# First experts of a two-layer transformer: written-out batches, masks two ahead, normalisation moved to ScalarE, sum to VectorE, the next layer prepared in parts

## The chip, the cores and the metric

The kernel runs on one core of a Trainium2 chip. The metric is the device time of one execution in microseconds (us), as the median of several runs. The engines are TensorE (PE; its weight loads are shown apart as PEld), VectorE (DVE), ScalarE (ACT), GpSimd (POOL), and SyncE (SP), which here only issues DMAs.

## The reference

Two transformer layers act on x of 8 batches x 256 tokens x 128 channels. Each layer normalises x, scales and shifts it by a modulation vector of the batch, runs attention with 16 heads, adds the gated result to x, normalises and modulates again, runs a mixture of experts and adds that, gated. Layer 0's attention is a difference of two softmaxes; layer 1's has a low-rank key and value path and multiplies the clipped scores by a decay matrix. Layer 0's experts, around which the change lies:

```python
scores = softmax(x @ wg + bg)                      # 16 experts, width 32 each
mask = one_hot(top_k(scores, 2)).sum(-2)
route = scores*mask / ((scores*mask).sum(0) + 1e-6) * B
_, seq_ids = top_k(route transposed to (E, B, S), S // 2)   # 128 of 256 tokens per expert and batch
xg = x[b_idx, seq_ids]
out = gelu(xg @ w1 + b1) @ w2 + b2
z = x + zeros.at[b_idx, seq_ids].add(out)
return (z - mean(z)) / sqrt(var(z) + 1e-5) * gamma + beta
```

Layer 1's experts are a shared expert and 8 routed ones of width 256, two per token, computed for all tokens and weighted.

## The kernel before

Every engine has its own instruction list; semaphores connect them. Batches are the unit of work: T = 256 tokens, in NT = 2 tiles of 128. The order on each engine is written by hand. Eight PSUM banks are shared out by stage: in layer 0's experts `ps_a` and `ps_b` (banks 0 to 3) hold masks, `ps_pv` (banks 4, 5) the sums z. In layer 1 `ps_a` holds scores, `ps_b` turned exponentials, `ps_pv` the products with v, and `ps_m` (banks 6, 7) everything small.

Layer 0's attention (`body`) ends near 255 us of the trace. Its last batches share their time with the routing (`choose`, `exp_logits`) and with the first hidden layer of the experts (`hidden` on PE, `gelu` on ACT), which is computed densely for all tokens. Then DVE picks the top 128 of 256 tokens for each of 128 (batch, expert) rows in 16 rounds (lines 1133 to 1137), and writes the selection as `selb` and `sel` (lines 1138, 1139). In the meantime PE runs the remaining hidden matmuls and then 34 filler matmuls (`keep_warm`), and ACT spreads the identity matrix for the masks (`spreading`).

The experts of batch b (`experts0`) are: PE spreads the selection over the hidden rows (`mask`, four bf16 matmuls, one batch ahead); DVE multiplies the hidden values by it (`mask_hidden`); PE sums, for each tile of tokens, four products with w2, the selected biases b2 and, last, the residual h2 by the identity (ACT copies it to `h2c` first); DVE takes mean and variance (bn_stats, bn_aggr); POOL takes the inverse deviation (an addition and a power); DVE normalises out of PSUM (`zn`); POOL multiplies by gamma, adds beta and adds into `x_all` (lines 626, 629, 632). `over_pairs` runs the first four batches in a hardware loop over pairs and writes the last four out. With each of these four goes a part of `body1(-1)`, the preparation of layer 1's first batch: ticks 0 and 1, 2 and 3, 4 and 5, and 6 to 15. Those hold: statistics of x (tick 0), the normalisation (2), its transposition on PE (4), the modulation on ACT (5), q and k on PE (6), their high halves on ACT (7), their low halves on DVE (8), after which SP loads `stack1` (`load_stack1`, 16 DMAs), and v (11, 12).

Then `run_loop` runs `body1` for layer 1's batches: 16 heads a batch, one per tick. For each head PE computes scores, DVE clips them (L1196), POOL multiplies by the decay (L655), DVE takes the maximum two ticks later (L1203), ACT the exponential (L830) one tick later, PE turns it (L1587), ACT copies it (L839), and PE multiplies by v (L1598) for four heads together. Weights w1 of layer 1's experts are split into high and low halves (`w1s`): ACT copies the high half at the start of layer 1 (`w1_high`, L908), after all of x is done, and DVE subtracts it for the low half between batch 0 and batch 1 (`w1_low`, L1251). PE waits for all of `zn` before the first scores.

## Time and profile before

| | |
|---|---|
| runs | 729.7, 724.03, 728.58 us; median 728.58 |
| profiled execution | 719.15 us, its span 717.4 us |
| mean granted clock of TensorE | 0.946 of 2.4 GHz |
| busy | PE 626.1, PEld 403.0, DVE 502.4, ACT 464.5, POOL 340.1 us |
| layer 0's attention and routing | up to about 286 us |
| layer 0's experts | about 286 to 332 us |
| layer 1's attention | about 332 to 570 us |
| layer 1's experts | to the end |

Times in rows are microseconds from the start of the span. A clock of 1.00 is 2.4 GHz, 0.50 is 1.2 GHz. An fp32 matmul of the kernel shows as two matmul instructions in the trace, a bf16 one as one.

### The profile page before, as it was taken

What the parts mean: (1) busy time and instruction counts of PE and PEld (TensorE: products, weight loads), DVE (VectorE), ACT (ScalarE), POOL (GpSimd) and SP (SyncE); (2) the same over time, 40 slices, a digit from 0 to 9 for tenths busy, and PEclk for the clock granted to TensorE, in tenths of its full rate; (3) what the DMA queues carried; (4) which work ended last, traced back from release to release, by engine and by line L of the source; (5) the groups of instructions that cost most, each with busy time, mean ns of one, the idle gap of its engine ahead of it and who ended that gap; (6) DMA issues with size and microseconds to landing.
All of it is one profiled execution on the core that took longest, in us unless ns stands there. A gap on an engine that the chain in (4) does not pass through costs nothing.

```text
span 717.4 us, 14931 instructions
## 1 busy us (share of the span) xinstructions
PE 626.1 (87%) x5061; PEld 403.0 (56%) x5062; DVE 502.4 (70%) x1211; ACT 464.5 (65%) x982; POOL 340.1 (47%) x567
## 2 busy tenths in 40 slices
PE   4789899898899988866989889889898799999996
PEld 2444444444444533755656556556565566988885
DVE  3668988988989468564778988988987221754456
ACT  2158888888888775013878889889899667033320
POOL 4253656766764510465657877877787100000000
PEclk9859999999999999995879999999999889999999
DMA  8313413422422000002102012012010000000000
GB/s 328 93 26 96 104 45 91 116 48 76 117 52 71 26 1 0 1 0 59 44 16 61 23 37 60 16 46 60 16 45 2 0 1 1 8 9 16 8 8 15
DMA packets 20301, 33.08 MB, mean 46 GB/s; under 512 B 4778, under 2 KB 12371, under 8 KB 20100
## 3 DMA queue, kind: packets, MB, share of 16 engines
q1 hardware_dynamic: 20196, 32.12, 16.5%
q8 instruction: 41, 0.67, 0.4%
q14 instruction: 32, 0.26, 0.1%
q0 software_dynamic: 32, 0.02, 0.0%
HBM read 8.95 MB, written 1.07 MB: 14 GB/s over the span
## 4 chain that ended last, share of the span: by engine, by line
PE 53%; DVE 19%; ACT 14%; issue 9%; POOL 4%; DMA 0%; DVEq 0%; POOLq 0%; ACTq 0%; SPq 0%
PE bank L1715 9%; PE bank L1660 7%; DVE negmax L984 7%; PE bank L1391 6%; PE bank L1370 5%; PE bank L1587 4%; ACT prob L830 4%; PE bank L1417 3%; PE bank L1598 3%; PE bank L1577 3%; DVE negmax L1203 2%; ACT hid L887 2%; PE bank L1406 2%; ACT probt L839 2%; DVE clip L1196 2%
## 5 line engine op out<-in xcount | busy, mean ns | idle before, releaser
L984 DVE TENSOR_REDUCE negmax<-bank 128x2 f32<-128x512 f32 x256 | 164.4, 686 | 29.0 <-PE bank L1370 27.7
L655 POOL TENSOR_TENSOR dec<-clip,w_late 128x512 f32<-128x512 f32 x128 | 139.2, 1094 | 49.8 <-DVE clip L1196 41.2
L697 ACT ACTIVATE probs<-bank 128x512 f32<-128x512 f32 x256 | 138.8, 595 | 34.9 <-PE bank L1377 33.8
L830 ACT ACTIVATE prob<-dec,negmax 128x256 f32<-128x256 f32 x256 | 116.6, 511 | 16.4 <-DVE negmax L1203 15.4
L1196 DVE TENSOR_SCALAR clip<-bank 128x512 f32<-128x512 f32 x128 | 87.1, 680 | 32.0 <-PE bank L1577 30.0
L1587 PE MATMUL bank<-w_early,prob 128*128 128x128 f32 x512 | 86.8, 294 | 14.8 <-ACT prob L830 14.5
L887 ACT ACTIVATE hid<-bank,w_late 128x512 f32<-128x512 f32 x72 | 49.4, 687 | 66.8 <-PE bank L1660 65.7
L1391 PE MATMUL bank<-probs,v 128*32 128x256 f32 x1024 | 83.4, 398 | 6.7 <-ACT ot L703 6.4
L1203 DVE TENSOR_REDUCE negmax<-dec 128x2 f32<-128x512 f32 x128 | 86.3, 675 | 0.0
L1370 PEld LDWEIGHTS bank<-stack 32*128 32x128 f32 x512 | 41.5, 194 | 72.9 <-DVE negmax L984 57.7
L839 ACT ACTIVATE probt<-bank 128x512 f32<-128x512 f32 x128 | 75.8, 593 | 10.1 <-PE bank L1587 10.0
L1370 PE MATMUL bank<-stack 32*128 32x256 f32 x512 | 68.1, 342 | 16.0 <-DVE negmax L984 14.8
L1587 PEld LDWEIGHTS bank<-w_early,prob 128*128 128x128 f32 x512 | 55.5, 144 | 35.6 <-ACT prob L830 23.1
L1577 PE MATMUL bank<-stack 32*128 32x256 f32 x256 | 66.1, 341 | 5.6 <-DVE clip L1196 2.9
L1715 PE MATMUL bank<-w_late,hid 128*128 128x128 f32 x576 | 67.6, 275 | 0.8 <-ACT hid L887 0.8
L1715 PEld LDWEIGHTS bank<-w_late,hid 128*128 128x128 f32 x576 | 66.1, 191 | 2.6 <-ACT hid L887 1.2
L1377 PE MATMUL bank<-stack 32*128 32x256 f32 x512 | 66.3, 336 | 0.1
L1660 PE MATMUL bank<-stack,w1s 128*128 128x512 f32 x216 | 64.3, 437 | 1.7 <-ACT hid L887 0.3
L1577 PEld LDWEIGHTS bank<-stack 32*128 32x128 f32 x256 | 39.2, 192 | 33.8 <-issue 20.0
L1660 PEld LDWEIGHTS bank<-stack,w1s 128*128 128x128 f32 x216 | 38.8, 201 | 24.0 <-ACT hid L887 17.5
L1310 DVE SCALAR_TENSOR_TENSOR acc<-bank,w,acc 128x128 f32<-128x128 f32 x112 | 39.3, 351 | 4.0
L1377 PEld LDWEIGHTS bank<-stack 32*128 32x128 f32 x512 | 39.5, 188 | 3.9 <-ACT probs L697 3.1
(225 smaller groups left out, 904.1 us busy)
## 6 DMA issues: line engine op xcount, KB each, us to landing
stack<-hl SPq DMA_DIRECT2D x96, 128.0 KB
stack<-hl SPq DMA_DIRECT2D x128, 64.0 KB, 2.1
w_late<-in_late SPq DMA_DIRECT2D x1, 3379.0 KB, 15.0
tabs<-table_rows SPq DMA_DIRECT2D x8, 256.0 KB, 3.2
tabs<-table_rows SPq DMA_DIRECT2D x8, 128.0 KB, 3.4
out<-x_all SPq DMA_DIRECT2D x8, 128.0 KB, 1.9
w_early<-in_early SPq DMA_DIRECT2D x1, 960.0 KB, 5.9
x_all<-in_x SPq DMA_DIRECT2D x1, 896.0 KB, 7.2
```

What stands on the lines that cost most here:

```text
L655: gp.tensor_tensor(dec[:, u % 4, :], clip[:, u % 2, :], wl("decay"), ALU.mult).then_inc(c_mul, 1)
L697: nc.scalar.activation(probs[:, r % 2, j, :], ps_t[n % 3][:, :], ACT.Exp, scale=SCALE0).then_inc(s_exp, 1)
L830: ins = nc.scalar.activation(prob1[:, h % 2, t * T:(t + 1) * T], dec[:, h % 4, t * T:(t + 1) * T], ACT.Exp, bias=negmax1[:, h % 4, t:t + 1])
L984: nc.vector.tensor_reduce(negmax[:, g, w, :, j], ps_s[n % 3][:, :].rearrange("p (t k) -> p t k", t=NT), AX.X, ALU.max, negate=True).then_i ...
L1196: nc.vector.tensor_scalar(clip[:, u % 2, :], ps_a[u % 2][:, :], -CLAMP / SCALE1, CLAMP / SCALE1, ALU.max, ALU.min).then_inc(c_clip, 1)
L1370: ins = mm(ps_s[(n + i) % 3][:, half_a], stack[rows, ka % SLOTS, 0, w, tok], stack[rows, ka % SLOTS, 1, w, :], start=True, stop=True)
L1377: ins = mm(ps_t[(mm_ + i) % 3][:, half_a], stack[rows, kb % SLOTS, 1, w, tok], stack[rows, kb % SLOTS, 0, w, :], start=True, stop=True)
L1391: ins = mm(ps_o[32 * j:32 * j + 32, w * T:(w + 1) * T], v32[:, t, J * g + j, :], probs[:, r % 2, j, t * T:(t + 1) * T], start=(t == 0), st ...
L1577: ins = mm(ps_a[h % 2][:, t * T:(t + 1) * T], stack1[rows_j, g, 0, t * 128:(t + 1) * 128], stack1[rows_j, g, 1, :], start=True, stop=True)
L1587: ins = nc.tensor.transpose(ps_b[h % 2][:, k * T + t * 128:k * T + (t + 1) * 128], prob1[:, h % 2, t * T + k * 128:t * T + (k + 1) * 128], ...
L1660: ins = mm(ps_b[n % 2][:, :], w1s[:, wp, cols], h4s[:, q % 2, xp, :], start=(wp + xp == 0), stop=(wp == 1))
L1715: mm(o, hid[:, q % 2, f, tok], wl("w2b", f * C, C), start=(f % 2 == 0), stop=(f % 2 == 1 and f >= 2))
```

## The change

The first experts run as a written-out sequence of eight batches on every engine (`over_pairs` is gone). Masks are made two batches ahead. The sums z use banks in the order 4, 5, 7, 6, 4, 5, 7, 4 (`ps_z`). The residual opens the accumulation in place of closing it, straight from `h2t`; for four batches it is opened before the filler matmuls, for the other four when the bank's earlier z has been normalised. POOL also computes minus mean times inverse deviation (`znm`), and ACT normalises out of PSUM (`z_normalise`). POOL multiplies by gamma and adds beta one batch behind (`z_affine`), and DVE adds into `x_all` two batches behind (`z_into_x`). Layer 1's preparation is cut in five: ticks 0 and 1 with batch 3, 2 and 3 with 4, 4 and 5 with 5, 6 to 8 with 6, 9 to 15 with 7. The wait for the last normalisations moves from the first scores to the first product with v. w1's high half is copied on ACT right after the spreading, its low half is subtracted on POOL in nine pieces before the first batch. In the routing the first exponential and the load of the GELU table change places with other ACT work, one hidden matmul moves behind the transpose of the routes, and there are 30 filler matmuls in place of 34.

```diff
-HIDDEN_AHEAD = 9
+HIDDEN_AHEAD = 8
...
-TOPK_WARM = 34
+TOPK_WARM = 30
+RESIDUAL_AHEAD = 4
...
+        ps_z = [banks[i][:, 0:T] for i in (4, 5, 7, 6, 4, 5, 7, 4)]
...
-        def over_pairs(eng, body, ahead):
-            with eng.Fori(0, B // 2 - 2) as pair:
-                for i in range(2):
-                    body(2 * pair + i, i)
-            for b in range(B - 4, B):
-                ahead(-1, [range(0, 2), range(2, 4), range(4, 6), range(6, H)][b - (B - 4)])
-                body(b, b % 2, last=(b == B - 1))
+        ahead = {3: range(0, 2), 4: range(2, 4), 5: range(4, 6), 6: range(6, 9), 7: range(9, H)}
         def ge(eng, s, value, least=1):
...
             gp.wait_ge(s_x0, 16)
             run_loop(gp, body, blocks_in, past=2, first=rows_out)
-            def experts0(b, i, last=False):
+            def z_inverse(b):
+                i = b % 2
                 gp.wait_ge(s_zmv, b + 1)
                 gp.tensor_tensor(zrs[:, i, :], zmv[:, i, :, 1], eps_c[:, :], ALU.add).then_inc(s_zeps, 1)
+                gp.tensor_tensor(znm[:, i, :], zmv[:, i, :, 0], minus[:, :], ALU.mult)
                 gp.wait_ge(s_zeps, b + 1)
                 gp.tensor_tensor(zrs[:, i, :], zrs[:, i, :], half[:, :], ALU.pow).then_inc(s_zrs, 1)
-                gp.wait_ge(s_zn, b + 3)
+                gp.wait_ge(s_zrs, b + 1)
+                gp.tensor_tensor(znm[:, i, :], znm[:, i, :], zrs[:, i, :], ALU.mult).then_inc(s_znm, 1)
+            def z_affine(b):
+                i = b % 2
+                gp.wait_ge(s_zn, b + 1)
                 gp.tensor_tensor(zg[:, i, :, :], zn[:, i, :, :], tabs[:, ds(b), 2, :].broadcast_to([128, NT, C]),
                                  ALU.mult).then_inc(s_zg, 1)
                 gp.wait_ge(s_zg, b + 1)
+                ge(gp, s_zx, b - 1)
                 gp.tensor_tensor(zb[:, i, :, :], zg[:, i, :, :], tabs[:, ds(b), 3, :].broadcast_to([128, NT, C]),
                                  ALU.add).then_inc(s_zb, 1)
-                gp.wait_ge(s_zb, b + 1)
-                gp.tensor_tensor(x_all[:, ds(NT * b, NT), :], x_all[:, ds(NT * b, NT), :], zb[:, i, :, :],
-                                 ALU.add).then_inc(s_zx, 1)
             def inverse_std1(i, b):
...
-            over_pairs(gp, experts0, body1)
+            def w1_low():
+                gp.wait_ge(f_w1h, 1)
+                for f in range(0, NF1, 2):
+                    cols = slice(f * 128, f * 128 + 256)
+                    ins = gp.tensor_tensor(w1s[:, 1, cols], wl("w1b")[:, cols], w1s[:, 0, cols].bitcast(F32), ALU.subtract)
+                ins.then_inc(f_w1l, 1)
+            gp.memset(minus[:, :], -1.0).then_inc(s_setg, 1)
+            w1_low()
+            gp.wait_ge(s_setg, 5)
+            for b in range(B):
+                body1(-1, ahead.get(b, ()))
+                z_inverse(b)
+                if b >= 1:
+                    z_affine(b - 1)
+            z_affine(B - 1)
...
                     pb, poff, pr, half_t = pv_step(b, p)
                     if half_t == 1 and pr % 2 == 1 and has(b, poff):
                         copy_pv(pb, pr // 2)
-                    if b == B and p == 10:
+                    if b == B and p == 8:
                         exp_logits(0, EARLY_TILES, 1)
+                    if b == B and p == 12:
                         table_for(ACT.Gelu)
                     if b == B + 1 and p == 13:
                         table_for(ACT.Exp)
...
-            def copy_h2(b, i):
-                nc.scalar.activation(h2c[:, i, :], h2t[:, ds(T * b, T)], ACT.Copy).then_inc(s_h2c, 1)
-            def experts0(b, i, last=False):
-                if not last:
-                    act.wait_ge(s_zn, b + 2)
-                    copy_h2(b + 1, 1 - i)
+            def w1_high():
+                act.wait_ge(s_rt, 1)
+                nc.scalar.activation(w1s[:, 0, :], wl("w1b"), ACT.Copy).then_inc(f_w1h, 1)
+            w1_high()
+            table_for(ACT.Exp)
             def body1(b, ticks=range(H)):
...
-            act.wait_ge(s_h2, B)
-            copy_h2(0, 0)
-            over_pairs(act, experts0, body1)
-            def w1_high():
-                act.wait_ge(s_zx, B)
-                nc.scalar.activation(w1s[:, 0, :], wl("w1b"), ACT.Copy).then_inc(f_w1h, 1)
-            run_loop(act, body1, past=2, first=w1_high, started=True, last=before_last1)
+            def z_normalise(b):
+                i = b % 2
+                act.wait_ge(s_znm, b + 1)
+                ge(act, s_zg, b - 1)
+                for t in range(NT):
+                    ins = nc.scalar.activation(zn[:, i, t, :], ps_z[b][:, t * C:(t + 1) * C], ACT.Identity,
+                                               scale=zrs[:, i, t:t + 1], bias=znm[:, i, t:t + 1])
+                ins.then_inc(s_zn, 1)
+            for b in range(B):
+                body1(-1, ahead.get(b, ()))
+                z_normalise(b)
+            run_loop(act, body1, past=2, started=True, last=before_last1)
...
-            def mask_hidden(b, i):
+            def mask_hidden(b):
+                i = b % 2
...
                                                   ALU.mult)
                 ins.then_inc(s_hm, 1)
-            def experts0(b, i, last=False):
-                if not last:
-                    mask_hidden(b + 1, 1 - i)
+            def z_moments(b):
+                i = b % 2
                 dve.wait_ge(s_z, b + 1)
                 for t in range(NT):
-                    ins = nc.vector.bn_stats(zst[:, i, t, :], ps_pv[i][:, t * C:(t + 1) * C])
+                    ins = nc.vector.bn_stats(zst[:, i, t, :], ps_z[b][:, t * C:(t + 1) * C])
                 ins.then_inc(s_zst, 1)
                 dve.wait_ge(s_zst, b + 1)
+                ge(dve, s_znm, b - 1)
                 hold(dve)
                 for t in range(NT):
                     ins = nc.vector.bn_aggr(zmv[:, i, t, :], zst[:, i, t, :])
                 ins.then_inc(s_zmv, 1)
-                dve.wait_ge(s_zrs, b + 1)
-                for t in range(NT):
-                    ins = nc.vector.tensor_scalar(zn[:, i, t, :], ps_pv[i][:, t * C:(t + 1) * C],
-                                                  zmv[:, i, t, 0:1], zrs[:, i, t:t + 1], ALU.subtract, ALU.mult)
-                ins.then_inc(s_zn, 1)
+            def z_into_x(b):
+                dve.wait_ge(s_zb, b + 1)
+                nc.vector.tensor_tensor(x_all[:, ds(NT * b, NT), :], x_all[:, ds(NT * b, NT), :], zb[:, b % 2, :, :],
+                                        ALU.add).then_inc(s_zx, 1)
             dve.wait_ge(s_ge, 16)
-            nc.vector.memset(spare[:, 0:1], 0.0).then_inc(s_zn, 2)
-            mask_hidden(0, 0)
+            mask_hidden(0)
+            mask_hidden(1)
             def ln_stats1(i, b):
                 for t in range(NT):
...
-            over_pairs(dve, experts0, body1)
+            for b in range(B):
+                body1(-1, ahead.get(b, ()))
+                z_moments(b)
+                if b + 2 < B:
+                    mask_hidden(b + 2)
+                if b >= 2:
+                    z_into_x(b - 2)
+            z_into_x(B - 2)
+            z_into_x(B - 1)
             def low1(q):
...
-            def w1_low():
-                dve.wait_ge(f_w1h, 1)
-                nc.vector.tensor_tensor(w1s[:, 1, :], wl("w1b"), w1s[:, 0, :].bitcast(F32),
-                                        ALU.subtract).then_inc(f_w1l, 1)
-            run_loop(dve, body1, past=2, aside=w1_low, started=True, last=before_last1)
+            run_loop(dve, body1, past=2, started=True, last=before_last1)
...
                 ins = nc.tensor.transpose(ps_a[1][:, t * 128:(t + 1) * 128],
                                           rt[:, t, :, :].rearrange("p b e -> p (b e)"), ident)
             ins.then_inc(s_rt, 1)
+            def residual(b):
+                for t in range(NT):
+                    mm(ps_z[b][:, t * C:(t + 1) * C], h2t[:, T * b + t * 128:T * b + (t + 1) * 128], ident,
+                       start=(t == 0), stop=False)
             for n in range(HIDDEN_AHEAD, 16):
                 hidden(n)
+            pe.wait_ge(s_ot, 4 * B)
+            for b in range(RESIDUAL_AHEAD):
+                residual(b)
             for _ in range(TOPK_WARM):
-                keep_warm(ps_m[0], 512)
+                keep_warm(ps_a[0], 512)
             pe.wait_ge(s_ge, 16)
             pe.wait_ge(s_gs, 2)
             pe.wait_ge(s_r, ROUTE_STEPS + 2 * (T // 16) + 2)
             pe.wait_ge(s_ot, 4 * B)
-            def mask(b, i):
+            def mask(b):
+                i = b % 2
                 for f in range(NF0):
                     ins = mm([ps_a, ps_b][i][f // 2][:, f % 2 * T:(f % 2 + 1) * T],
-                             spread[:, ds((E0 * b + 4 * f) * F0, 128)], selb[:, :], start=True, stop=True)
+                             spread[:, (E0 * b + 4 * f) * F0:(E0 * b + 4 * f) * F0 + 128], selb[:, :], start=True, stop=True)
                 ins.then_inc(s_mask, 1)
-            def experts0(b, i, last=False):
-                if not last:
-                    mask(b + 1, 1 - i)
+            def experts0(b):
+                i = b % 2
                 pe.wait_ge(s_hm, b + 1)
-                pe.wait_ge(s_h2c, b + 1)
-                pe.wait_ge(s_zn, b + 1)
+                if b >= RESIDUAL_AHEAD:
+                    pe.wait_ge(s_zn, [1, 2, 3, 5][b - RESIDUAL_AHEAD])
+                    residual(b)
                 for t in range(NT):
-                    o = ps_pv[i][:, t * C:(t + 1) * C]
+                    o = ps_z[b][:, t * C:(t + 1) * C]
+                    tok = slice(t * 128, (t + 1) * 128)
                     for f in range(NF0):
-                        mm(o, hm[:, i, f, t * 128:(t + 1) * 128], wl("w2", f * C, C), start=(f == 0), stop=False)
-                    mm(o, sel[:, t * 128:(t + 1) * 128], b2m[:, ds(b), :].rearrange("p a c -> p (a c)"),
-                       start=False, stop=False)
-                    ins = mm(o, h2c[:, i, t * 128:(t + 1) * 128], ident, start=False, stop=True)
+                        mm(o, hm[:, i, f, tok], wl("w2", f * C, C), start=False, stop=False)
+                    ins = mm(o, sel[:, tok], b2m[:, b, :], start=False, stop=(t == NT - 1))
                 ins.then_inc(s_z, 1)
+                if b + 2 < B:
+                    mask(b + 2)
             def scores1(b, h):
                 n, g, j = 16 * b + h, h // 4, h % 4
...
             def pv1(b, r):
...
+                if b == 0 and r == 0:
+                    pe.wait_ge(s_zn, B)
...
-            mask(0, 0)
-            over_pairs(pe, experts0, body1)
-            pe.wait_ge(s_zn, B + 2)
+            mask(0)
+            mask(1)
+            for b in range(B):
+                if b == 5:
+                    pe.wait_ge(s_zn, 4)
+                body1(-1, ahead.get(b, ()))
+                experts0(b)
```

## Rows read from the trace of the kernel before

**Rows 1.** The page, granted clock in 40 slices of the span, in tenths.
```profile
PEclk9859999999999999995879999999999889999999
```

**Rows 2.** Timeline, end of the selection and first batch: start, us, engine, line, operation.
```profile
276.44 3.61 ACT L802 ACTIVATE spread<-w_early 128x4096 bf16<-128x4096 f32 x1
...
285.10 0.29 DVE L1138 TENSOR_SCALAR selb<-route 128x256 bf16<-128x256 f32 x1
...
292.57 0.49 DVE L1154 BATCH_NORM_STATS2 zst<-bank 128x6 f32<-128x128 f32 x2 [3.47 <-PE bank L1566]
```

**Rows 3.** Timeline, one batch of the loop over pairs.
```profile
300.86 1.16 PE L1563 MATMUL bank<-w_late,hm 128*128 128x128 f32 x8 [1.07 <-DVE hm L1144]
...
302.31 0.19 POOL L622 TENSOR_TENSOR zrs<-zmv,eps_c 128x2 f32<-128x2 f32 x1
...
302.59 0.70 POOL L624 TENSOR_TENSOR zrs<-zrs,half 128x2 f32<-128x2 f32 x1
...
303.64 0.60 PE L1550 MATMUL bank<-selb,spread 128*128 128x256 bf16 x4
303.97 1.27 DVE L1144 TENSOR_TENSOR hm<-h,bank 128x512 f32<-128x512 f32 x2
...
304.24 0.72 POOL L626 TENSOR_TENSOR zg<-zn,tabs 128x256 f32<-128x256 f32 x1 [0.95 <-DVE zn L1163]
305.15 0.72 POOL L629 TENSOR_TENSOR zb<-zg,tabs 128x256 f32<-128x256 f32 x1 [0.19 <-POOL zg L626]
...
306.75 0.19 POOL L622 TENSOR_TENSOR zrs<-zmv,eps_c 128x2 f32<-128x2 f32 x1
```

**Rows 4.** Windows: length, busy PE, PEld, DVE, ACT, POOL, PEclk, DMA share, GB/s.
```profile
288.00:292.00 4.00, 4.00 (x21) 4.00 (x22) 1.10 (x2) 0.00 (x0) 0.00 (x0) 0.57 0.02 4
...
312.00:316.00 4.00, 2.21 (x18) 1.71 (x17) 2.87 (x7) 0.98 (x2) 2.92 (x6) 1.00 0.00 0
...
324.00:328.00 4.00, 4.00 (x21) 4.00 (x21) 0.00 (x0) 0.38 (x1) 0.93 (x2) 0.50 0.32 76
...
364.60:377.20 12.60, 12.23 (x57) 7.98 (x57) 8.12 (x14) 9.20 (x21) 7.53 (x10) 0.59 0.00 0
```

**Rows 5.** Timeline, last batch of the experts and first head of layer 1.
```profile
329.64 0.49 DVE L1154 BATCH_NORM_STATS2 zst<-bank 128x6 f32<-128x128 f32 x2 [6.38 <-PE bank L1566]
...
330.50 0.20 POOL L622 TENSOR_TENSOR zrs<-zmv,eps_c 128x2 f32<-128x2 f32 x1 [5.49 <-DVE zmv L1159]
...
332.83 0.69 DVE L1196 TENSOR_SCALAR clip<-bank 128x512 f32<-128x512 f32 x1 [0.59 <-PE bank L1577]
...
334.60 1.09 POOL L655 TENSOR_TENSOR dec<-clip,w_late 128x512 f32<-128x512 f32 x1
334.68 2.12 ACT L908 ACTIVATE w1s<-w_late 128x2304 fp32r<-128x2304 f32 x1 [9.72 <-POOL x_all L632]
...
336.40 0.68 DVE L1203 TENSOR_REDUCE negmax<-dec 128x2 f32<-128x512 f32 x1
...
338.11 0.91 ACT L830 ACTIVATE prob<-dec,negmax 128x256 f32<-128x256 f32 x2
```

**Rows 6.** Timeline of SP and DVE: stack load, equal steps of batches 0 to 2.
```profile
323.29 3.16 SPq L471 DMA_DIRECT2D stack<-hl  x4
...
349.01 0.75 DVE L1221 TENSOR_TENSOR hl<-bank,hl 128x256 fp32r<-128x256 f32 x2
...
359.38 3.07 DVE L1251 TENSOR_TENSOR w1s<-w_late,w1s 128x2304 fp32r<-128x2304 f32 x1
...
379.65 0.75 DVE L1221 TENSOR_TENSOR hl<-bank,hl 128x256 fp32r<-128x256 f32 x2
...
406.33 0.74 DVE L1221 TENSOR_TENSOR hl<-bank,hl 128x256 fp32r<-128x256 f32 x2
```

**Rows 7.** Instructions on the tile x_all: ns min/median/max, first and last start.
```profile
L1186 DVE TENSOR_SCALAR xn<-x_all,meanvar,rstd x32: 333/342/1125, 313.8 to 568.4; 128x128 f32<-128x128 f32 x32
...
L1063 DVE TENSOR_TENSOR x_all<-x_all,ob x1: 424/424/424, 259.9 to 259.9; 128x256 f32<-128x256 f32 x1
```

More of the change, by code:

```diff
@@ L133, in build @@
         eps_c = sb("eps_c", [128, NT])
+        minus = sb("minus", [128, NT])
         spare = sb("spare", [128, 256])
@@ L232, in build @@
         hm = sb("hm", [128, 2, NF0, T])
-        h2c = sb("h2c", [128, 2, T])
         zn = sb("zn", [128, 2, NT, C])
@@ L239, in build @@
         zrs = sb("zrs", [128, 2, NT])
+        znm = sb("znm", [128, 2, NT])
         s_b2 = sem("b2_loaded")
@@ L252, in build @@
         s_zst, s_zmv, s_zeps, s_zrs, s_zn = (sem(f"z_{n}") for n in ("stats", "meanvar", "eps", "rstd", "normal"))
-        s_h2c = sem("h2_copied")
+        s_znm = sem("z_negative_mean")
         s_zg, s_zb, s_zx = sem("z_gamma"), sem("z_beta"), sem("z_added")
```

## The prediction

> **What bounds the kernel now.** I read the page first, for where TensorE (PE) loses its clock: in the row of slices PEclk falls below 9 in the middle of the span, just where the first layer's experts and the start of the second layer lie [rows 1]. Then the timeline of that stretch. The experts run from about 288 to 330 us, one batch after another, and their steady period is 4.44 us (302.31 to 306.75). PE does a batch in 24 instructions, 2.78 us (300.86 to 303.64), and waits 1.07 us for DVE's masked hidden values. What fills the period is a ring: POOL's inverse deviation, DVE's normalisation, DVE's next mask, and POOL's three 0.72 us operations that stand ahead of the next inverse deviation [rows 3]. So POOL and the order of the ring bound this stage, not PE. The last batch pays more: the next layer's projections, stack load and v are all ahead of it, PE falls to half clock (0.50 between 324 and 328), and its sum is ready only at 329.64 [rows 4, 5]. Layer 1's first clip starts at 332.83, its first exponential at 338.11; ScalarE (ACT) copies w1's high half for 2.12 us and then reloads a function table [rows 5]. Later one 3.07 us DVE instruction, w1's low half at 359.38, stands between two heads [rows 6], and a stretch of 12.6 us at clock 0.59 follows [rows 4].
>
> Each fp32 matmul shows as two matmul instructions, so I count instructions: 20 per batch without the residual product, 24 with it, 0.116 us each at full clock (2.78/24).
>
> **The change, part by part.**
>
> *Before the experts.* The early exponential, and the GELU table load, trade places with copies; such a load fills most of the 1.31 us between the end of ACT's w1 copy (336.80) and the first exponential [rows 5]. The transpose of the routes goes ahead of one hidden matmul. PE and ACT have hidden layers and GELUs to do there in any case, so I take 0, with ends of 0.3 us lost and 1.3 us gained. Four residuals (16 instructions, 1.9 us) replace four filler matmuls while PE waits for the top-k: 0.
>
> *w1's halves, early.* ACT finishes the spreading copy at 280.05 [rows 2]; the 2.12 us copy then ends near 282.2, and a table load follows in idle time. POOL starts nine pieces of 256 columns there, at least 0.72 us each by its other 256-column operations [rows 3], until 289 or later. POOL has nothing else to do until the first moments, but DVE's two selections run at 285.10 and just after [rows 2], beside these pieces. An SBUF-to-SBUF tensor_scalar of DVE took 0.33 us at best and 1.13 us at worst [rows 7], and where I looked the long ones lay beside POOL's decay products. So each may lose between 0 and 0.8 us, both 0 to 1.6; I take 0.7, half a POOL piece per selection. It is on the path.
>
> The Trainium skill, "SBUF — State Buffer", section "Who interferes with whom", says that DVE and POOL share a port pair under an exclusive lock, and that the later instruction waits for the whole of the earlier. By it the two selections would lose up to 1.4 us, and the sum below would be 15.1. The long tensor_scalar rows agree with it.
>
> *The experts.* Before, the first batch's sum is read at 292.57 [rows 2] at a clock of 0.57 [rows 4]. PE's idle time before it stays, so the low clock stays; four instructions fewer take off 0.5, the selections add 0.7: z(0) at 292.7. From there PE no longer waits for the ring, because a mask is written two batches ahead and there are four banks for z. A mask costs about 0.5 us (four bf16 matmuls, 0.60 with the overlap of their ends [rows 3]). Batches 1 to 3: 0.5 + 2.32 each, z(3) at 301.1; batch 4 with residual: 0.5 + 2.78, 304.4. DVE per batch: moments 0.9 (329.64 to POOL's start at 330.50 [rows 5]), mask 1.27 [rows 3], sum 0.42 [rows 7] = 2.6, just inside PE's 2.8.
>
> POOL per batch: two small operations and the power, 0.28 + 0.2 + 0.70, the last product 0.2, then 0.72 + 0.19 + 0.72 = 3.05 us [rows 3], for the sum is gone to DVE and one product is new. It runs from 296.4 (z(1) + 0.9): iteration 1 ends at 299.45, 2 at 302.5. Batch 3 begins with layer 1's inverse deviation (1.0), so its own is ready at 304.9 and ACT's two normalisations at 305.9; ACT's pair of twice that width takes 0.91 [rows 5]. Batch 5 on PE waits for this (bank 6 must be empty before layer 1's x is transposed there): a new stall of 1.0 us, since PE is free at 304.9. Behind it: transposes 0.4 and the batch 2.78, z(5) at 309.1. Batch 6: mask 0.5, q and k 0.95, 2.78: 313.3. Batch 7: v 0.5, 2.78: 316.6. POOL ends iteration 6 at 317.25, waits for z(7)'s moments (317.5), ends 7 at 320.55 and the last affine at 322.2. DVE must add z(6) and z(7) into x before it may clip, 0.42 more: the first clip starts at 322.8. That tail, 6.2 us from z to clip, is longer than before (3.2). Gain: 332.83 - 322.8 = 10.0 us.
>
> *The layer's inputs in parts.* Low parts of q and k are ready about z(5) + 0.5 + 0.95 + 0.8 (ACT) + 0.75 (DVE) = 312.1. The SP queue's first four transfers took 3.16 us [rows 6], so heads 0 to 3 are there at 315.3, ahead of z(7). Even one batch later they would come before the first clip, which is the cover. Scores 0 and 1 then lie waiting in their banks.
>
> *Start of layer 1.* Clip to exponential took 5.28 us: POOL was busy with x until 334.60, ACT until 338.11 although the maximum was there at 337.08 [rows 5]. Now clip 0.7, decay 1.1, third clip 0.7, maximum 0.7 and the hand-overs give about 3.5. Gain 1.8. The low clock of this start is left as it is: PE will have waited about 5 us for the clip.
>
> *DVE without w1's low half.* Equal steps of successive batches are at 349.01, 379.65 and 406.33: 30.64 us with the long instruction, 26.68 without, though the second has more side work [rows 6]. Gain 4.0, between 3.07 (only the instruction) and 4.3.
>
> Sum: 10.0 + 1.8 + 4.0 = 15.8 us. The profiled execution took 719.15 us (span 717.4), so it would take 703.4. It is 9.4 us below the median of the timed runs, 728.58, which run from 724.03 to 729.7; taking the same gain from the median gives 712.8.
>
> **Rivals.** (A) *POOL and DVE block each other.* The eight sums and POOL's products both read SBUF. What speaks for it is the 1.13 us tensor_scalar [rows 7]; against it, that no row shows a two-input DVE sum beside POOL: the one of 0.42 us [rows 7] met an idle POOL. If each POOL iteration grows from 3.05 to between 3.5 and 3.9 us, seven of them are 3.2 to 6 us, of which POOL's waits in the forecast (0.4, 1.15, 0.25) take 1.8; with 0.9 more for the selections the gain is 2.3 to 5.1 us less, 715 to 718. The rule of the skill named above gives this case.
>
> (B) *Slower: PE's clock stays at 1.2 GHz through the experts.* The place is the first batch, which starts at 0.57; it decides if the clock is not back by batch 1. The stage has 176 matmul instructions of batches and 14 of the next layer at 0.232, and 24 mask instructions at 0.22: 49.4 us in place of 28.6. The 20.8 us more leave 5.0 us lost, 733.6. Against it: the clock was 1.00 between 312 and 316 with PE busy only 2.21 of 4 us [rows 4], and PE will be busier than that.
>
> (C) *Faster: the clock is up at layer 1's start*, because PE is ready earlier. About 12 us there run at half clock as they do after w1's low half; at most half of it, 6 us, would go: 707. Against it is the wait for the first clip.
>
> (D) *It moves the wait only.* If the sums of z(6) and z(7) came so late that DVE's first clip stayed at 332, only w1's part and the head would remain, 5.8 us, 722.8: no change that can be told.
>
> **How the numbers follow.** Forecast 0.60 (own range 708 to 718), A 0.20, C 0.08, B 0.06, D 0.06. Predicted time 713. The range begins at 704 (C with the lower end of the runs) and ends at 722 (A with the spread of the runs, 4 us). About 1% (7.3 us) is what a measurement can tell: faster means below 721.3. Faster 0.82 (the forecast but for a little, A, C), same 0.12 (D and the upper ends), slower 0.06 (B).
>
> **What would show it.** Right: PE's batches about 2.8 us apart from z(1) to z(4); first clip near 323; PE's clock 1.00 through the experts and no fall after layer 1's first batch; equal steps of batches 0 and 1 some 26.5 us apart. Wrong: POOL iterations over 3.4 us; DVE sums over 0.6 us; selections over 0.6 us each; a clock under 0.9 between the first batch and the last; the first stack load landing after z(7).

## The result, and the profile after

The changed kernel took 703.12 us (median of 4 executions, 698.51 to 703.89), the kernel before beside it 726.31 us (4 executions, 723.81 to 729.7, three of them those that the forecast started from): ratio 0.9665, 95% interval 0.96 to 0.9729. Ratios leave out executions that lie over 1.5% above the fastest of the same kernel, so a ratio can differ from that of two medians. The forecast was 713 with a range of 704 to 722. The direction was right; the time lies 0.9 us below the range. The profiled execution took 702.83 us (span 701.0), where the forecast's sum for the profiled execution said 703.4.

The granted clock over the span, from the page of the changed kernel, answers to [rows 1]; the gap in the middle (5, 8, 7 between 323 and 377 us) has become one slice of 6 (315 to 333), with an 8 before it and an 8 later.

```profile
PEclk9859999999999999896998999999999989999999
```

The timeline of the changed kernel from the selections to layer 1's third batch (start, us, engine, line, operation) answers to [rows 2, 3, 5, 6]. Its first rows: POOL's nine pieces start on the end of ACT's copy and lie beside both selections, which take 0.82 and 0.69 us in place of 0.29.

```profile
278.84 2.11 ACT L832 ACTIVATE w1s<-w_late 128x2304 fp32r<-128x2304 f32 x1
...
281.03 6.29 POOL L687 TENSOR_TENSOR w1s<-w_late,w1s 128x256 fp32r<-128x256 f32 x9 [20.86 <-ACT w1s L832]
...
283.13 0.82 DVE L1159 TENSOR_SCALAR selb<-route 128x256 bf16<-128x256 f32 x1
283.99 0.69 DVE L1160 TENSOR_SCALAR sel<-route 128x256 f32<-128x256 f32 x1
...
291.69 0.50 DVE L1175 BATCH_NORM_STATS2 zst<-bank 128x6 f32<-128x128 f32 x2 [3.53 <-PE bank L1600]
...
298.45 0.20 POOL L618 TENSOR_TENSOR zrs<-zmv,eps_c 128x2 f32<-128x2 f32 x1
...
299.42 0.42 DVE L1186 TENSOR_TENSOR x_all<-x_all,zb 128x256 f32<-128x256 f32 x1
...
300.56 0.46 DVE L1175 BATCH_NORM_STATS2 zst<-bank 128x6 f32<-128x128 f32 x2
...
303.34 0.49 DVE L1175 BATCH_NORM_STATS2 zst<-bank 128x6 f32<-128x128 f32 x2
...
304.79 0.44 PE L1436 MATMUL bank<-w_early,xn 128*128 128x128 f32 x2 [1.05 <-ACT zn L923]
...
315.94 0.50 DVE L1175 BATCH_NORM_STATS2 zst<-bank 128x6 f32<-128x128 f32 x2 [2.49 <-PE bank L1600]
...
316.68 0.50 PE L1612 MATMUL bank<-stack 32*128 32x256 f32 x4 [0.77 <-DMA stack<-hl]
...
319.69 0.93 DVE L1186 TENSOR_TENSOR x_all<-x_all,zb 128x256 f32<-128x256 f32 x1 [2.65 <-POOL zb L632]
...
321.23 0.42 DVE L1186 TENSOR_TENSOR x_all<-x_all,zb 128x256 f32<-128x256 f32 x1 [0.62 <-POOL zb L632]
321.57 0.68 DVE L1217 TENSOR_SCALAR clip<-bank 128x512 f32<-128x512 f32 x1
...
322.31 0.79 PE L1612 MATMUL bank<-stack 32*128 32x256 f32 x2 [5.13 <-DVE clip L1217]
...
324.85 0.91 ACT L846 ACTIVATE prob<-dec,negmax 128x256 f32<-128x256 f32 x2 [5.84 <-DVE negmax L1224]
...
336.31 0.74 DVE L1242 TENSOR_TENSOR hl<-bank,hl 128x256 fp32r<-128x256 f32 x2
...
361.00 0.75 DVE L1242 TENSOR_TENSOR hl<-bank,hl 128x256 fp32r<-128x256 f32 x2
...
390.16 0.74 DVE L1242 TENSOR_TENSOR hl<-bank,hl 128x256 fp32r<-128x256 f32 x2
...
499.37 0.74 DVE L1242 TENSOR_TENSOR hl<-bank,hl 128x256 fp32r<-128x256 f32 x2
```

Then, in order of time: batches are 2.78 us apart (300.56 to 303.34), in place of 4.44. PE waits 1.05 us before batch 5. PE waits 0.77 us for the first stack load, which lands only after the moments of z(7) have begun (315.94), but well ahead of the first clip. The first clip waits for DVE's two last sums, and PE waits 5.13 us for it. Equal steps of batches 0 and 1 are 24.69 us apart, the next 29.16.

Windows of the changed kernel (columns as in [rows 4]): first batch at half clock, experts at full clock, layer 1's start low, and a later low stretch that lies in the step of 29.16.

```profile
288.00:292.00 4.00, 4.00 (x21) 3.81 (x20) 0.47 (x3) 0.00 (x0) 0.00 (x0) 0.50 0.00 0
296.00:316.00 20.00, 18.39 (x156) 17.28 (x154) 12.78 (x50) 6.13 (x16) 17.04 (x37) 1.00 0.05 12
318.00:336.00 18.00, 11.79 (x42) 7.97 (x42) 13.11 (x25) 8.47 (x21) 13.15 (x19) 0.62 0.14 35
381.00:390.00 9.00, 9.00 (x47) 5.76 (x48) 6.43 (x12) 6.28 (x16) 6.05 (x11) 0.62 0.00 0
```

### The profile page after: what moved, and what is told of

The parts are those of the page before. It is cut to its first block, busy times and chain, and to the rows that moved or that the text cites. A ratio compares the mean times of both kernels' runs of the same rounds, so it can differ in the third digit from the quotient of the medians.

```text
span 701.0 us, 14873 instructions
## 1 busy us (share of the span) xinstructions
PE 618.3 (88%) x5057; PEld 399.0 (57%) x5058; DVE 498.1 (71%) x1201; ACT 467.7 (67%) x991; POOL 344.7 (49%) x585
## 4 chain that ended last, share of the span: by engine, by line
PE 53%; DVE 19%; ACT 15%; issue 9%; POOL 4%; DMA 0%; ACTq 0%; DVEq 0%; SPq 0%; POOLq 0%
PE bank L1756 9%; DVE negmax L1005 7%; PE bank L1697 6%; PE bank L1415 6%; PE bank L1394 6%; ACT prob L846 4%; PE bank L1622 4%; PE bank L1441 3%; PE bank L1635 3%; ACT hid L903 3%; PE bank L1612 2%; PE bank L1430 2%; DVE negmax L1224 2%; DVE clip L1217 2%; ACT probt L855 2%
## 5 line engine op out<-in xcount | busy, mean ns | idle before, releaser
L1217 DVE TENSOR_SCALAR clip<-bank 128x512 f32<-128x512 f32 x128 | 87.1, 681 | 29.3 <-PE bank L1612 28.4
```

The costliest lines, as they stand in the source:

```text
L1217: nc.vector.tensor_scalar(clip[:, u % 2, :], ps_a[u % 2][:, :], -CLAMP / SCALE1, CLAMP / SCALE1, ALU.max, ALU.min).then_inc(c_clip, 1)
```

## The experiments

The totals of one kernel spread over 14 to 18 us (one variant's nearly 22), so beside the median each run is read by stages of its one profile. In brackets behind a median are the shortest and longest execution and their number, behind a ratio its 95% interval. D is the time from the first read of z(0) to layer 1's first exponential. D was 45.5 us before and 33.2 after.

**The two kernels again.** No edit.

> The kernel before, unchanged, to see how its executions differ. Theory 1 (the forecast's gain of 15.8 us was right between like executions, and the 719.15 us execution that it was read from is an early one of a wide spread): times spread over 719 to 730 us, ratio 0.995 to 1.005, and the long executions are long in stretches that the change does not touch (layer 0, or the last experts) as often as in those it does. Theory 2 (the usual execution of before loses 5 to 9 us more than the profiled one in the very stretch that the change rewrites): a profile near 726 us shows the first clip of layer 1 at 337 to 342 us, or batches 0 to 1 of layer 1 over 33 us apart, with layer 0's end still at 286.

> The changed kernel, unchanged. Both theories: ratio 0.960 to 0.973, times 698 to 704 us. Theory 1: its executions spread as widely as those of before (5 to 8 us). Theory 2: they spread less than those of before, since the variable stretch is gone.

Before: 720.98 us (716.16 to 729.83, 12 executions), ratio 0.9983 [0.9948, 1.0017]. After: 701.55 (696.14 to 704.12, 6), ratio 0.9694 [0.9639, 0.9748]. The profiled execution of before took 729.83 us here, 10.7 more than the first one; its top-k began at 280.11 in place of 269.36, 10.75 later, ahead of everything changed. The windows of the two executions of before, the shorter first:

```profile
228.00:240.00 12.00, 10.82 (x131) 5.79 (x127) 8.26 (x18) 9.77 (x22) 5.71 (x13) 1.00 0.13 38
240.00:265.00 25.00, 21.62 (x164) 11.39 (x161) 11.82 (x73) 18.17 (x36) 6.77 (x12) 0.99 0.01 2
```

```profile
228.00:240.00 12.00, 10.82 (x131) 5.56 (x131) 9.36 (x20) 9.64 (x22) 5.40 (x13) 1.00 0.15 38
240.00:265.00 25.00, 23.35 (x148) 13.05 (x147) 7.21 (x51) 13.80 (x28) 5.89 (x10) 0.53 0.01 2
```

PE did the same up to 240 (10.82 us busy of 12, 131 instructions), and then ran 25 us at 0.53 in one and 0.99 in the other. D was 45.4 in the longer one, so what made it long lies ahead of the experts. The changed kernel has this fall as well in some executions (below), so it belongs to neither.

**w1's halves alone, and without them.** The first kernel is the one before with w1's halves early; the second the changed one with them late.

```diff
+ w1_high(); table_for(ACT.Exp)     # ACT, after the spreading
+ w1_low()                          # POOL, ahead of the first moments
- first=w1_high                     # ACT, layer 1's first head
- aside=w1_low                      # DVE, after layer 1's first batch
```

> Before, with one part of the change alone: w1's high half copied by ScalarE right after the spreading copy, its low half subtracted by GpSimd in nine pieces before the first batch. Forecast's terms: 4.0 us for the low half off VectorE, 1.0 us for the first exponential that no longer waits for ScalarE, 0.7 us lost on the selections: 4.3 us, ratio 0.994. Rival: without the 3.07 us stall the clock does not fall after layer 1's first batch, and the part is worth 7 us or more, ratio 0.990 or less.

> The changed kernel with that part undone: w1's halves are made where the kernel before makes them. Forecast's terms: 4.3 us of the gain go, ratio to before 0.973 if the whole is 0.9675. Rival: 7 us or more go, ratio 0.977 or more.

Before with halves early: 724.66 us (712.27 to 729.99, 8), ratio 0.9855 [0.9779, 0.9931]; changed with halves late: 704.76 (699.98 to 715.11, 6), 0.9719 [0.9653, 0.9785]. Between the shortest executions of each kind the halves are worth 3.9 (716.16 to 712.27) and 3.8 us (699.98 to 696.14); but the median of the first says a loss of 3.5. The stages do not settle it either. From the first clip to batch 2's step the late kernel took 42.73 us and the changed one 39.43 in its first profile, but 41.50 in its third. From the first exponential to the last equal step (499.37 in the changed kernel) it took 175.0, the changed kernel 174.5, 172.4 and 175.0 in its three profiles. The profile of the first has half clock from 237 to 267, and its step of batches 1 to 2, without the long instruction, took 32.07 us over another low stretch:

```profile
356.75 0.74 DVE L1233 TENSOR_TENSOR hl<-bank,hl 128x256 fp32r<-128x256 f32 x2
...
388.82 0.74 DVE L1233 TENSOR_TENSOR hl<-bank,hl 128x256 fp32r<-128x256 f32 x2
```

The late kernel has the one long instruction back, and its selections at 0.29 us.

```profile
344.29 3.08 DVE L1268 TENSOR_TENSOR w1s<-w_late,w1s 128x2304 fp32r<-128x2304 f32 x1
```

**Routing part alone, 38 fillers, fillers in layer 1's start.** The first on the kernel before, the others on the changed one.

```diff
- HIDDEN_AHEAD = 9                  # first kernel: 8, exponential at p == 8, table load at 12
- TOPK_WARM = 30                    # second kernel
+ TOPK_WARM = 38
+ if b == 0 and u == 1:             # third kernel, layer 1's body on PE
+     for _ in range(22): keep_warm(ps_b[1], 512)
```

> Before, with the routing part alone: first exponential two steps earlier, GELU table load two steps later, one hidden matmul behind the transpose of the routes. Theory 1 (a fixed gain that the forecast priced at 0): the top-k starts 2.0 us earlier in an execution with an undisturbed end of layer 0 (267.4 in place of 269.4), ratio 0.997, and some executions still show half clock at layer 0's end and take over 725 us. Theory 2 (the shorter wait of TensorE there also keeps its clock up): no execution over 723 us, ratio 0.990 or less.

> The changed kernel with 38 filler matmuls ahead of the selections in place of 30, so that TensorE idles about 0.3 us before the masks, not 2. Theory: the idle time before the masks is what lets the first batch run at half clock; the first sum is then ready at 289.0 in every execution (it was 291.7 in one profile and 289.0 in another), time 0 to 2.7 us less, median 1.3 us less, ratio 0.966 to 0.969. Rival: the clock falls there whatever TensorE does, or the fillers delay the masks: same or up to 1 us longer.

> The changed kernel with 22 filler matmuls on TensorE between the second and third scores of layer 1, where it waits about 5 us for the first clip. Theory (the forecast's case C): the wait is what costs the clock; with it filled, clock 0.95 or more from 316 to 336, first layer batch 4 to 6 us shorter, ratio 0.961 to 0.964. Rival: the ring of clip, decay, maximum and exponential sets the pace there, and the clock costs only 1 us, ratio 0.968.

720.7 us (713.75 to 725.36, 12), ratio 1.0002 [0.9959, 1.0046]; 706.77 (702.08 to 716.59, 6), 0.9845 [0.9792, 0.9898]; 706.2 (703.73 to 710.96, 5), 0.9833 [0.9794, 0.9873]. The totals show no gain of the routing part, and its top-k began at 269.40, as before (269.36). But that execution came to the routing 0.8 us late (251.73 in place of 250.91), with a low clock from 165 to 174, and the part gave the 0.8 us back: from there to the first GELU it took 5.02 us in place of 5.82. The changed kernel has 5.03 (249.96 to 254.99). The kernel before, then the routing part alone:

```profile
250.91 0.30 ACT L710 ACTIVATE ok<-bank 128x144 f32<-128x144 f32 x1
...
256.73 1.49 ACT L775 ACTIVATE h<-bank,w_late 128x512 f32<-128x512 f32 x2 [0.74 <-PE bank L1494]
```

```profile
251.73 0.30 ACT L710 ACTIVATE ok<-bank 128x144 f32<-128x144 f32 x1
...
256.75 1.44 ACT L776 ACTIVATE h<-bank,w_late 128x512 f32<-128x512 f32 x2
```

This profile shows one thing more, since its experts are those of the kernel before. Its clock was 1.00 in the last batch, where the kernel before had 0.50 [rows 4], its last z came 7.15 us after the one ahead of it in place of 10.04, and D was 42.7 in place of 45.5. So up to 2.9 us of the change's gain in D is half clock in one batch, which the kernel before does not have in every execution.

```profile
324.00:328.00 4.00, 1.31 (x13) 1.12 (x13) 1.47 (x7) 0.00 (x0) 1.04 (x3) 1.00 0.35 86
```

With eight more fillers PE waited 0.05 us before the first mask and the first batch had full clock; with 30 it was either way. In the changed kernel's first profile PE waited 1.98 us there, and the clock was 0.56 from the first mask to z(0); in its second one it waited 0.15 us, and the clock was 1.00:

```profile
284.94 1.10 PE L1585 MATMUL bank<-selb,spread 128*128 128x256 bf16 x8 [1.98 <-DVE sel L1160]
```

```profile
284.36 1.03 PE L1585 MATMUL bank<-selb,spread 128*128 128x256 bf16 x8
```

All 17 profiles are alike: over the same stretch the eight with long waits (1.97 to 3.57 us) have 0.55 to 0.74, the nine with short ones (0.05 to 1.06 us) 1.00. One profile with 38 fillers does not show that they hold the clock in every execution, and no gain in the total is shown.

The fillers in layer 1's start only moved the low stretch. The clock was 1.00 up to the first exponential, but 0.62 from 333 to 342, behind it, where the changed kernel has 0.62 from 318 to 336. From the first exponential (333.07) to the next step it took 11.45 us at a mean clock of 0.70, in the changed kernel 11.46 at 0.62, 10.94 at 0.65 and 11.88 at 0.58 in its three profiles. So full clock ahead of the first exponential was worth nothing; what it would give behind it, this run does not show. Both profiles have the fall in layer 0: here the one with 38 fillers.

```profile
240.00:257.00 17.00, 16.70 (x112) 9.26 (x108) 5.13 (x43) 8.55 (x18) 2.66 (x5) 0.52 0.00 1
```

**Parts of the experts' stage undone, one each, on the changed kernel.** Sum back on POOL; normalisation back on DVE; layer 1's preparation split as before; masks one ahead.

```diff
+ gp.tensor_tensor(x_all.., x_all.., zb.., ALU.add)        # POOL, for DVE's z_into_x
+ nc.vector.tensor_scalar(zn.., ps_z.., zmv.., zrs..)      # DVE, for ACT's; znm gone
- ahead = {3: 0-1, 4: 2-3, 5: 4-5, 6: 6-8, 7: 9-15}
+ ahead = {4: 0-1, 5: 2-3, 6: 4-5, 7: 6-15}
- mask(b + 2)  # PE and DVE, behind batch b
+ mask(b + 1)  # ahead of batch b
```

> The changed kernel with the sum into x back on GpSimd (0.72 us each there, 0.42 on VectorE). Forecast's pricing: GpSimd needs 3.05 + 0.2 + 0.72 = 4.0 us a batch, seven batches 6.4 us more, less 1.8 us of its waits, and VectorE no longer holds the first clip: the clip starts at 2 us earlier to 4 us later; first exponential about 3 us later, ratio 0.973. Rival (ports block each other in the changed kernel): taking the sum off VectorE gains or loses nothing, ratio 0.969.

> The changed kernel with the normalisation of z back on DVE, and POOL's two small products for it gone. Theory (what made the batches 2.7 to 3 us apart is that DVE no longer normalises, and residuals and masks are ahead): DVE has 0.9 of moments, 1.27 of mask, 0.75 of normalisation and 0.42 of sum, 3.35 us and a wait for the inverse deviation on top, so batches 1 to 4 are 3.3 to 3.8 us apart, and the first clip comes 1 to 4 us later after the first z; total 1 to 4 us longer. Rival (POOL alone sets the pace, so its 0.4 us less a batch decides): batches not further apart than in the changed kernel, and the total the same or up to 2 us shorter.

> The changed kernel with layer 1's preparation divided over the last four batches as in the kernel before (two, two, two and the rest). Theory (the ten us of the experts' stage are in good part the last batch, which no longer has q, k, the stack load and v all ahead of it): the last z comes 1 to 3 us later after the first one, first z to first exponential 33.5 to 36 us against 32.6, total 1 to 3 us longer. Rival (the four banks and masks ahead hide it, POOL ends the stage in any case): first z to first exponential within 0.5 us of 32.6, total the same.

> The changed kernel with each mask made one batch ahead, as in the kernel before. Theory (the ring of mask, moments and inverse deviation is what the second mask ahead opens): TensorE waits for the masked hidden values in each batch again, batches 3.3 to 4 us apart, first z to first exponential 35 to 38 us, total 3 to 5 us longer. Rival (with normalisation and sums gone from the ring, one batch ahead is enough): batches 2.7 to 3.2 us apart, total within 1 us of the changed kernel.

In this order: 705.28 us (701.37 to 715.88, 6), ratio 0.981 [0.9759, 0.9861], D 35.9; 709.67 (700.71 to 722.49, 6), 0.9771 [0.9698, 0.9843], D 32.7; 710.18 (699.93 to 714.4, 6), 0.9741 [0.966, 0.9822], D 36.2; 706.59 (700.09 to 715.02, 6), 0.976 [0.9697, 0.9823], D 33.5. The unchanged kernel has D 33.2 where the clock was still low when z(0) was read, as it was with the sum on POOL and with the normalisation on DVE, and 32.6 where it was not, as with the old split and with masks one ahead; each is compared with its like. So by one profile each the sum's move is worth 2.7 us of D, the split 3.6, the second mask ahead 0.9; ScalarE's normalisation costs 0.5. That is 6.7 of the 12.3 us between 45.5 and 33.2. The banks and the residuals ahead were not taken back alone, one part can cover for another, and the totals are too far spread to show any of these. For the normalisation my theory fell: batches 3 and 4 came 3.7 and 4.0 us after the ones ahead of them, as it said, but the later ones caught up, perhaps because what follows z waits for POOL. For the masks it fell too: 0.9 us in place of 3 to 5. With the old split the last z is late again, since the preparation stands in front of it and half clock falls on its batch (1.92 us for eight instructions that take 1.06 at full clock); the 3.6 us hold both:

```profile
318.28 0.71 PE L1673 MATMUL bank<-wrec,ht 128*128 128x128 f32 x4 [2.77 <-DVE hl L1242]
...
319.37 1.92 PE L1599 MATMUL bank<-w_late,hm 128*128 128x128 f32 x8
...
323.33 0.49 DVE L1175 BATCH_NORM_STATS2 zst<-bank 128x6 f32<-128x128 f32 x2 [5.11 <-PE bank L1600]
```

With the sum on POOL the first clip comes early (316.90), and the decay product behind it waits for POOL's affine operations and sums:

```profile
316.90 0.69 DVE L1215 TENSOR_SCALAR clip<-bank 128x512 f32<-128x512 f32 x1 [0.51 <-PE bank L1606]
...
321.58 0.72 POOL L635 TENSOR_TENSOR x_all<-x_all,zb 128x256 f32<-128x256 f32 x1
322.26 1.09 POOL L658 TENSOR_TENSOR dec<-clip,w_late 128x512 f32<-128x512 f32 x1
```

**A yardstick, w1's low half behind the selections, the last sums late, and both.** The last two affine pairs and sums go to heads 9 to 14 of layer 1's first batch.

```diff
+ gp.wait_ge(s_r, ROUTE_STEPS + 2 * (T // 16) + 2)   # POOL, ahead of w1's low half
+ if b == 0 and u in (9, 12): z_affine(..)           # POOL, layer 1's body
+ if b == 0 and u in (11, 14): z_into_x(..)          # DVE, layer 1's body
```

> The changed kernel once more, as the yardstick for the three variants beside it. If its length goes with the clock as it did before, its executions lie between 696 and 705 us, the short ones with a mean clock near 0.957 and the long ones near 0.94; the median is 700 to 704.

> POOL's nine pieces of w1's low half wait until the top-k is done and then run beside the selections all the same only if the wait ends before them. Theory (POOL delays DVE's selections): selections back at 0.29 us each, the first hidden mask about 0.9 us nearer to the top-k, but the pieces then end 4 to 6 us later, beside the first masks and POOL's first moments; the total is 0 to 1 us shorter. Rival (the selections do not matter, or the pieces only hit the next DVE instruction): selections 0.29 us, the hidden masks longer by what the selections gained, and the total the same within 0.5 us or longer, because POOL's first batch starts late.

> The changed kernel, with the last two batches' gamma, beta and sum into x taken out of the stretch between the last z and the first clip, and put into the later heads of layer 1's first batch. Theory (the tail of 5.6 us from the last moments to the first clip, and 3.3 us from there to the first exponential, is POOL's two affine pairs and DVE's two sums): first clip within 1.5 us of the last moments, first exponential 4 to 5 us earlier than in the changed kernel, total 3.5 to 5 us shorter, up to 10 us if the half clock of layer 1's start goes with the wait of TensorE for the first clip. Rival (the stretch is set by the first stack load and by the projections, or the 2.9 us of POOL work and 0.8 us of DVE work only come back in the heads): total shorter by less than 1 us.

> Both of the edits tried before on the changed kernel at once: the last two sums go into layer 1's heads, and w1's low half waits for the selections. Theory (the shorter tail is real, and the clock that fell later in layer 1 when it was tried alone follows from TensorE being busier there): first z to first exponential 28.4 us as with the late sums alone, against 32.6, and a stretch of half clock with steps of 29 to 30 us somewhere between batches 3 and 7 again; total 2 to 4 us below the changed kernel between the fastest executions. Rival (that later fall was chance): the same 28.4 us, all steps from batch 3 on 27.3 us, total 4 to 6 us below the changed kernel.

Changed kernel 705.78 us (696.93 to 713.85, 6), ratio 0.9732 [0.9657, 0.9808], three of six longer than the 705 expected; selections first 704.94 (698.27 to 711.29, 6), 0.9755 [0.9691, 0.9818]; late sums 702.77 (698.32 to 711.81, 6), 0.974 [0.9683, 0.9796]; both 702.96 (699.46 to 709.7, 6), 0.9768 [0.9707, 0.9828]. The yardstick's profile has half clock from 240 to 257, and its 708.75 us stand against 702.83 and 698.27 in the two profiles of the same kernel that have no such stretch there. With the wait, POOL's pieces no longer touch the selections:

```profile
287.00 0.29 DVE L1160 TENSOR_SCALAR selb<-route 128x256 bf16<-128x256 f32 x1
287.33 0.29 DVE L1161 TENSOR_SCALAR sel<-route 128x256 f32<-128x256 f32 x1
```

From the start of the selections to z(0) that is 0.5 us less than the yardstick, too little for the totals. The late sums did at their place what was expected: D 28.4 in both, 4.2 us less. Yet the total is not shown to be shorter, for much of it is lost later: from the first exponential to the last equal step the two kernels took 176.7 and 176.8 us, the changed one 172.4 to 175.0. In the kernel with late sums, steps that take 27.3 us elsewhere take 29.60 and 29.61, each over a low stretch. The start of layer 1 lost less for it: with both edits the clock was 0.62 for 9 us there and twice 9 us later, in the changed kernel 18 us there and 9 us later, 27 us in both.

```profile
407.04 0.74 DVE L1245 TENSOR_TENSOR hl<-bank,hl 128x256 fp32r<-128x256 f32 x2
...
436.64 0.74 DVE L1245 TENSOR_TENSOR hl<-bank,hl 128x256 fp32r<-128x256 f32 x2
...
466.25 0.74 DVE L1245 TENSOR_TENSOR hl<-bank,hl 128x256 fp32r<-128x256 f32 x2
```

```profile
426.00:435.00 9.00, 7.97 (x40) 4.97 (x40) 6.46 (x16) 6.07 (x14) 5.57 (x8) 0.62 0.00 1
456.00:465.00 9.00, 8.04 (x39) 4.92 (x40) 6.35 (x15) 6.29 (x14) 5.43 (x9) 0.62 0.00 1
```

```profile
321.00:330.00 9.00, 8.00 (x32) 5.74 (x33) 7.03 (x12) 6.07 (x15) 6.07 (x8) 0.62 0.14 35
375.00:384.00 9.00, 7.97 (x40) 4.95 (x40) 6.43 (x16) 6.07 (x14) 5.54 (x8) 0.62 0.00 0
405.00:414.00 9.00, 8.05 (x39) 4.96 (x40) 6.37 (x15) 6.28 (x14) 5.47 (x9) 0.62 0.00 0
```

The first fence is the timeline and the second the windows of the late sums alone, the third the windows with both edits. Both profiles have low stretches further on, as the theory said. But the kernel with the sum on POOL, whose D is longer, has such steps as well (28.50 and 28.42, at a clock of 0.81 from 459 to 468 and from 486 to 495), so that the shorter start moved the fall is not shown; why it comes there is open. No version is shown to beat the changed kernel.

## Why the prediction was wrong

**The step that failed** is the last of the sum: "taking the same gain from the median gives 712.8". The base, 728.58, was the median of three executions, and I took their spread (724.03 to 729.7) for the kernel's. Over 68 later executions the kernel before has a median of 720.4 and runs from 713.6 to 729.9; four are longer than 728.58. The profiled 719.15 was the ordinary one. The changed kernel has a median of 703.3 over 16 (696.1 to 713.9). The difference, 17.1 us, stands against a sum of 15.8: 720.4 - 15.8 = 704.6 would have been within 1.5 us. Whether the first three were long by chance is open: only 16 of the 68 lie above 724.03. The half clock at layer 0's end accounts for the one pair of the kernel before that was compared, and the totals go with the mean granted clock (0.958 to 0.921 before, 0.957 to 0.919 after). That each long execution has it there is not shown.

The range has a slip of its own beside this. Its low end was to be case C with the lower end of the runs, which is 724.03 - 15.8 - 6 = 702.2; the 704 that was written does not follow from these words, and 702.2 would have held the result.

**The terms**, by the two profiled executions. The spans differ by 16.4 us: z(0) is read 0.9 earlier, D is 12.4 shorter, from the first exponential to the last equal step 2.9 less pass (177.4 to 174.5), and 0.2 lies behind. The last equal step of the kernel before:

```profile
515.50 0.74 DVE L1221 TENSOR_TENSOR hl<-bank,hl 128x256 fp32r<-128x256 f32 x2
```

That this is near 15.8 is in part luck, since terms that were off cancel:

- *Before the experts*, 0: the top-k began 2.0 us earlier (267.38). 0.8 of it is the routing part, which the forecast put at nothing within -0.3 to 1.3; 1.0 stood already in layer 0's attention, which the change does not touch, and 0.2 lies behind. The 1.0 is not explained.
- *Selections*, 0.7 lost: 0.93 here, both being stretched, and 0.4 in the changed kernel's second profile, where only one was (0.29 and 0.70); with the pieces behind them both took 0.29. The Trainium skill, "SBUF — State Buffer", section "Who interferes with whom", says that whichever of DVE and POOL issues first holds their shared port pair for its whole instruction, while the other waits. The selections agree (0.82 and 0.69), and so does the second profile, where the one of 0.29 began 0.09 us before a POOL piece and that piece took 0.78 in place of 0.72.
- *The experts*, 10.0: z(0) to the first clip went from 40.26 to 29.88, 10.4. Batches 2.8 us apart, the 1.0 us stall at batch 5 (1.05) and the tail of 6.2 us (5.6) came about where they were put. Up to 2.9 of the 10.4 is the half clock of the old last batch. The forecast's reason, masks two ahead and four banks, is shown in part: the second mask ahead is worth 0.9, the banks were not taken back alone, and the sum and the split carry the most. "The low clock stays" in the first batch held in this profile; in the second, with a wait of 0.15 us, the batch ended 2.1 us sooner after the mask.
- *Start of layer 1*, 1.8: 2.0 (5.28 to 3.28).
- *DVE without w1's low half*, 4.0: 2.9 over all of layer 1's equal steps. The step of batches 0 to 1 fell by 5.95 us, but the next grew by 2.48 through a low stretch after layer 1's first batch, which I had said would not come. The runs with this part alone leave its size open.

Two signs that I had named as wrong came: selections over 0.6 us each, and a first stack load that landed after z(7). The load cost nothing, because the first clip waited for the sums.

**The rivals.** (A) happened at the selections and at one sum of eight, which took 0.93 us, the others about 0.42; POOL's small products beside sums took up to 0.44 us in place of 0.20, but its iterations stayed near 3.0 us (305.34 to 308.32 for that of batch 4). (B) no: 1.00 from 296 to 316. (C) no: the clock was 0.62 from 318 to 336, and the run with fillers moved the low stretch and did not take it away, so what full clock would give there is open; that the time came out past its 707 is the base's doing. (D) no: the first clip came 11.3 us earlier.

## What to carry to other kernels

Make a sum against the profiled execution's own time, and before it is carried over to a median ask whether that median rests on a handful of executions whose clock differs. Undo each part once: here normalisation on another engine, which had a clear reason, was worth nothing in its stage, and the split of the next layer's preparation was worth most. When one execution shows no gain at a milestone, look whether it was already late before the edited place. After a stage is shortened, follow the equal steps to the end of the layer before the gain is counted.

## What was not expected of the hardware

TensorE's clock fell to 1.2 GHz for 17 to 25 us in layer 0's end in some executions and not in others, after 12 us in which TensorE was equally busy (10.82 us, 131 instructions in both). Low stretches in layer 1 came at different steps in different profiles; with 4.2 us taken out of its start, two lay 60 to 150 us later, and a step over one took up to 2.3 us more.
